# First feed-forward step with tokens in rows, and a new order of the work around the output projection

**Trace summary.** The page is one execution under the profiler, slowest core; times in us unless marked ns, Lnnn a source line. Parts: engine busy times, 40 slices in busy tenths (PEclk is TensorE's granted clock), DMA queues, the critical chain, the costliest instruction groups (busy, mean ns, idle before and its releaser), DMA issues.

```text
span 162.5 us, 3009 instructions; the slowest of 8 cores (159.0 to 162.5 us)
## 1 busy us (share of the span) xinstructions
PE 154.1 (95%) x1253; PEld 122.2 (75%) x1253; DVE 116.0 (71%) x164; ACT 83.7 (51%) x111; POOL 41.2 (25%) x37
## 2 busy tenths in 40 slices
PE   7949899999999999999998999999999999999993
PEld 2416777768568776656564799999889999988883
DVE  0378557989983669679858795987597979689332
ACT  0255977286446996697403797533495530430200
POOL 4121872969999930000001100000000000000000
PEclk9995999999999999999999999999999999999999
DMA  4899999900096002930049900194420000000003
GB/s 130 128 252 343 372 274 293 271 24 2 3 272 245 0 4 48 345 129 4 0 138 267 373 0 4 21 317 178 141 121 0 0 4 0 0 2 0 4 0 129
DMA packets 6077, 19.66 MB, mean 121 GB/s; under 512 B 816, under 2 KB 1072, under 8 KB 5808
## 3 DMA queue, kind: packets, MB, share of 16 engines
q1 hardware_dynamic: 5440, 18.48, 36.2%
q10 hardware_dynamic: 624, 0.99, 2.2%
HBM read 18.95 MB, written 0.52 MB: 120 GB/s over the span
## 4 chain that ended last, share of the span: by engine, by line
PE 77%; DVE 8%; ACT 5%; DMA 5%; POOL 1%; issue 1%; SPq 0%; DVEq 0%
PE quad L571 8%; DVE neg_max L892 6%; DMA y<-x_in 5%; PE quad L575 4%; PE quad L549 4%; PE last L554 4%; PE quad L554 4%; PE last L550 4%; PE quad L550 4%; PE last L549 4%; PE bank L274 3%; PE bank L422 3%; PE quad L403 3%; PE bank L275 3%; PE bank L276 3%; PE quad L353 2%
## 5 line engine op out<-in xcount | busy, mean ns | idle before, releaser
L892 DVE TENSOR_REDUCE neg_max<-quad 128x4 f32<-128x2048 f32 x8 | 18.3, 2293 | 2.8 <-PE quad L353 2.7
L672 ACT ACTIVATE gu_hi<-gu_raw 128x1024 fp32r<-128x1024 f32 x16 | 16.2, 1050 | 0.0
L461 PE MATMUL last<-warm 128*128 128x512 bf16 x45 | 14.1, 458 | 1.0 <-POOL warm L599 1.0
L640 POOL TENSOR_TENSOR gu_lo<-gu_raw,gu_hi 128x1024 fp32r<-128x1024 f32 x6 | 14.2, 2401 | 0.0
L612 POOL TENSOR_TENSOR rstd<-var_eps,neg_half 128x1 f32<-128x1 f32 x6 | 3.6, 593 | 38.4 <-DVE var_eps L862 38.4
L818 ACT ACTIVATE h_abs<-h 128x512 f32<-128x512 f32 x8 | 5.1, 632 | 15.5 <-DVE h L1039 15.5
L909 DVE TENSOR_TENSOR gu_lo<-gu_raw,gu_hi 128x1024 fp32r<-128x1024 f32 x10 | 11.8, 1217 | 1.6 <-ACT gu_hi L672 1.6
L549 PE MATMUL quad<-xn2T_hi,gu_hi 128*128 128x256 f32 x48 | 12.1, 285 | 0.0
L550 PE MATMUL last<-xn2T_hi,gu_lo 128*128 128x256 f32 x48 | 12.0, 283 | 0.0
L550 PE MATMUL quad<-xn2T_hi,gu_lo 128*128 128x256 f32 x48 | 12.0, 283 | 0.0
L549 PE MATMUL last<-xn2T_hi,gu_hi 128*128 128x256 f32 x48 | 12.0, 283 | 0.0
(11 more groups left out here) (180 smaller groups left out, 433.2 us busy)
## 6 DMA issues: line engine op xcount, KB each, us to landing
gu_raw<-w_gu_in SPq DMA_DIRECT2D x16, 512.0 KB, 6.9
dn_raw<-w_down_in SPq DMA_DIRECT2D x8, 512.0 KB, 5.7
wqk_raw<-w_qk_in SPq DMA_DIRECT2D x3, 512.0 KB, 12.5
wv_raw<-w_v_in SPq DMA_DIRECT2D x1, 1024.0 KB, 13.4
wo_raw<-w_o_in SPq DMA_DIRECT2D x1, 1024.0 KB, 22.4
x_other<-x_in ACTq DMA_DIRECT2D x2, 256.0 KB, 6.1
y<-x_in SPq DMA_DIRECT2D x2, 256.0 KB, 6.0
wqk_raw<-w_qk_in SPq DMA_DIRECT2D x2, 256.0 KB, 11.1
```

The lines of the kernel that those rows point to most:

```text
L461: nc.tensor.matmul(bank[:], warm[:], warm[:].unsqueeze(1).to_broadcast([P, 4, P]), start=True, stop=True)
L640: nc.gpsimd.tensor_tensor(piece(WLO, s, p), piece(RAW, s, p), piece(WHI, s, p).bitcast(F32), ALU.subtract).then_inc(lo_done[s, *p], 1)
L672: return nc.scalar.activation(dst, src, ACT.Copy)
L892: nc.vector.tensor_reduce(neg_max[:, g, t, 0:P:HD], quad[:], AX.X, ALU.max, negate=True)\
```

**Old kernel.**

| what | value |
|---|---|
| time, median of 3 (range) | 163.76 us (163.53 to 164.65) |
| the profiled execution: its time / span of its slowest core | 164.3 us / 162.5 us |
| spans of the eight cores | 159.0 to 162.5 us |
| busy: PE, PEld, DVE, ACT, POOL | 154.1, 122.2, 116.0, 83.7, 41.2 us |
| share of the chain that ended last: PE, DVE, ACT, DMA | 77%, 8%, 5%, 5% |
| mean granted TensorE clock of the slowest core | 0.989 |

**Computes.**

```python
x = x + attn(layernorm(x))            # lora_linear for q, k, v, o; softmax(q k^T * SCALE) v
z = layernorm(x)
h = silu(z @ w_gate) * (z @ w_up)     # (4, 512, 2048)
g = h.reshape(B, S, I // 4, 4)
_, idx = top_k(abs(g), 2)             # keep 2 of each 4
h_sparse = (g * mask(idx)).reshape(B, S, I)
x = x + h_sparse @ w_down
```

**Patch.**

- `last_sums` adds the last batch's probabilities first and the folded sum last, and stands ahead of the last `weigh`.
- The output projection is made tile by tile of 128 tokens, all groups of one tile and then all of the next; before, group 0 stood ahead of the last `weigh`.
- VectorE writes oT_hi of the last group ahead of oT_lo of the last but one, and normalises both token tiles itself (before, ScalarE did tile 0). The second tile's transposes stand behind the first matmuls of the feed-forward.
- In the first feed-forward step the tokens are stationary (128 at a time) and the weights move, 512 columns in each matmul, so h has tokens on the partitions. Its mask is made in that layout, and TensorE transposes h (eight 128 x 128 blocks) in the middle of the second step's `gate_up`; then `down(0)` uses it as before.
- Low parts of later weights move to other places on VectorE and ScalarE, and fewer filler matmuls are issued.

The mask's own instructions keep their number and sizes and are left out here.

```diff
-WARM_UP, WARM_LN, WARM_LN_MID, WARM_LN_LATE = 20, 8, 2, 2
+WARM_UP, WARM_LN, WARM_LN_LATE = 20, 3, 3
...
-        ps_oproj, ps_ln2, ps_last_sums = banks[2:4], (banks[6], banks[7], banks[5]), banks[0]
+        ps_oproj, ps_ln2, ps_last_sums = banks[2:4], banks[6:8], banks[0]
         ps_gu = ((banks[0], banks[1]), (banks[4], banks[5]), (banks[6], banks[7]))
+        ps_hT = (banks[4], banks[5])
...
-                pe.wait_ge(added, 2 * (G - 1) + 1)
-                tiles = [p_fold[:]] + [probs[:, (BATCHES_OF_SCORES - 1) % RING, :, i * Q:(i + 1) * Q] for i in range(KH)]
+                pe.wait_ge(exp_done, 2 * BATCHES_OF_SCORES)
+                tiles = [probs[:, (BATCHES_OF_SCORES - 1) % RING, :, i * Q:(i + 1) * Q] for i in range(KH)] + [p_fold[:]]
                 for i, src in enumerate(tiles):
+                    if i == KH:
+                        pe.wait_ge(added, 2 * (G - 1) + 1)
                     for j in range(GH):
                         mm = nc.tensor.matmul(ps_last_sums[j * HD:(j + 1) * HD, Q:2 * Q], ones[:, 0:HD], src[:, j, :],
                                               start=i == 0, stop=i == KH)
                 mm.then_inc(sum_ready, 1)
...
-            def project_o(g, tokens=range(QT)):
-                pe.wait_ge(oT_hi_done, g + 1)
-                if g == 0:
-                    pe.wait_ge(w_lo_done["o"], 2)
-                for t in tokens:
-                    at = slice(t * P, (t + 1) * P)
+            def project_o(t):
+
+                at = slice(t * P, (t + 1) * P)
+                for g in range(G):
+                    if t == 0:
+                        pe.wait_ge(oT_hi_done, g + 1)
+                        if g == 0:
+                            pe.wait_ge(w_lo_done["o"], 2)
                     for w_part in (wo_hi, wo_lo):
                         nc.tensor.matmul(ps_oproj[t][:], oT_hi[:, g, at], w_part[:, g, :],
                                          start=g == 0 and w_part is wo_hi, stop=False)
                     if t == 0:
                         pe.wait_ge(oT_lo_done, g + 1)
                     mm = nc.tensor.matmul(ps_oproj[t][:], oT_lo[:, g, at], wo_hi[:, g, :], start=False, stop=g == G - 1)
-                    if g == G - 1:
-                        mm.then_inc(oproj_ready, 1)
+                mm.then_inc(oproj_ready, 1)
...
-            project_o(0)
+            last_sums()
             weigh(BATCHES_OF_SCORES - 1)
-            last_sums()
-            project_o(1)
-            project_o(2, (0,))
-            project_o(G - 1, (0,))
-            project_o(2, (1,))
-            project_o(G - 1, (1,))
-            keep_warm(WARM_LN, banks[4])
-            for i, (chunks, at) in enumerate(LN2_PARTS):
-                pe.wait_ge(xn_ready, TT + i + 1)
-                for c in range(chunks.start, chunks.stop):
-                    mm = nc.tensor.transpose(ps_ln2[i][:, (c - chunks.start) * P:(c - chunks.start + 1) * P],
-                                             xn2[:, at.start // P, c * P:(c + 1) * P], ident[:])
+            for t in range(QT):
+                project_o(t)
+            keep_warm(WARM_LN, banks[5])
+
+            def transpose_x2(t):
+                pe.wait_ge(xn_ready, TT + t + 1)
+                for c in range(KT):
+                    mm = nc.tensor.transpose(ps_ln2[t][:, c * P:(c + 1) * P], xn2[:, t, c * P:(c + 1) * P], ident[:])
                 mm.then_inc(ln_ready, 1)
-                if i == 0:
-                    keep_warm(WARM_LN_MID, banks[4])
-            keep_warm(WARM_LN_LATE, banks[4])
-
-            def gate_up(s, i):
+
+            def first_gate_up(t, part):
+
+                at = slice(t * P, (t + 1) * P)
+                dst = ps_gu[t][part][:].rearrange("p (j n) -> p j n", j=J)
+                w_hi_k = [gu_hi[0][:, :, part, k * P:(k + 1) * P] for k in range(KT)]
+                w_lo_k = [gu_lo[0][:, :, part, k * P:(k + 1) * P] for k in range(KT)]
+                if part == 0:
+                    pe.wait_ge(ln_hi_done, TT + t + 1)
+                    if t == 0:
+                        for p in GU_PIECES:
+                            pe.wait_ge(lo_done[0, *p], 1)
+                for k in range(KT):
+                    nc.tensor.matmul(dst, xn2T_hi[:, k, at], w_hi_k[k], start=k == 0, stop=False)
+                    nc.tensor.matmul(dst, xn2T_hi[:, k, at], w_lo_k[k], start=False, stop=False)
+                if part == 0:
+                    pe.wait_ge(ln_done, TT + t + 1)
+                for k in range(KT):
+                    mm = nc.tensor.matmul(dst, xn2T_lo[:, k, at], w_hi_k[k], start=False, stop=k == KT - 1)
+                mm.then_inc((gate_ready, up_ready)[part], 1)
+
+            def transpose_h(t):
+                pe.wait_ge(h_kept, 2)
+                for j in range(J):
+                    mm = nc.tensor.transpose(ps_hT[t][:, j * P:(j + 1) * P], h_rows[:, t, j, :], ident[:])
...
+                mm.then_inc(hT_ready, 1)
...
+            def gate_up(s, i, parts=range(2)):
                 n = PAIRS * s + i
-                if n == 0:
-                    pe.wait_ge(ln_hi_done, TT + len(LN2_PARTS))
+                if n == 2 * PAIRS:
+
+                    pe.wait_ge(hT_hi_done, QT)
+                    pe.wait_ge(hT_lo_done, QT)
...
+            transpose_x2(0)
+            keep_warm(WARM_LN_LATE, banks[5])
+            first_gate_up(0, 0)
+            transpose_x2(1)
+            first_gate_up(0, 1)
+            first_gate_up(1, 0)
+            first_gate_up(1, 1)
+            gate_up(1, 0)
+            gate_up(1, 1, (0,))
+            for t in range(QT):
+                transpose_h(t)
+            gate_up(1, 1, (1,))
+            down(0)
+            gate_up(2, 0)
+            gate_up(2, 1)
+            gate_up(3, 0)
+            gate_up(3, 1)
...
-            act.wait_ge(x2_kept, 1)
-            normalise_act(TT, xn2[:, 0, :], y[:, 0, :], 1)
-            for i, (chunks, at) in enumerate(LN2_PARTS):
-                act.wait_ge(ln_ready, TT + i + 1)
-                hi_of(xn2T_hi[:, chunks, at], ln2_part(i)).then_inc(ln_hi_done, 1)
+
+            for t in range(QT):
+                act.wait_ge(ln_ready, TT + t + 1)
+                hi_of(xn2T_hi[:, :, t * P:(t + 1) * P], ln2_part(t)).then_inc(ln_hi_done, 1)
             for p in DN_PIECES:
                 hi_part(0, p)
-            for p in GU_PIECES[0:2]:
-                hi_part(2, p)
             for s in range(SB):
                 gate(s, 0)
+                if s == 0:
+                    hi_part(2, GU_PIECES[0])
                 size(s, 0)
                 if s == 0:
-                    for p in GU_PIECES[2:]:
+                    for p in GU_PIECES[1:3]:
                         hi_part(2, p)
-                    for p in DN_PIECES:
-                        hi_part(1, p)
                 if s == 2:
                     hi_part(3, DN_PIECES[0])
                 gate(s, 1)
                 size(s, 1)
                 if s == 0:
+                    hi_part(2, GU_PIECES[3])
+                    for p in DN_PIECES:
+                        hi_part(1, p)
                     hi_part(2, DN_PIECES[0])
                 if s == 1:
                     for p in GU_PIECES:
...
+                if s == 0:
+                    for t in range(QT):
+                        act.wait_ge(hT_ready, t + 1)
+                        hi_of(hT_hi[0][:, :, t * P:(t + 1) * P], ps_hT[t][:].rearrange("p (j n) -> p j n", j=J))\
+                            .then_inc(hT_hi_done, 1)
+                    continue
...
             normalise_o(G - 2)
-            oT_lo_part(G - 2)
             normalise_o(G - 1)
             dve.wait_ge(o_normed, G)
+
+            dve.wait_ge(oT_hi_done, G - 1)
             nc.vector.tensor_scalar(oT_hi[:, G - 1, :], o_norm[:, (G - 1) % 2, :], bias[:, 2, G - 1:G], None, ALU.add)\
                 .then_inc(oT_hi_done, 1)
+            oT_lo_part(G - 2)
             oT_lo_part(G - 1)
             dve.wait_ge(residual_step, QT)
-            for t in range(QT):
+
+            def add_residual(t):
                 dve.wait_ge(oproj_ready, t + 1)
                 nc.vector.tensor_tensor(y[:, t, :], ps_oproj[t][:], y[:, t, :], ALU.add).then_inc(x2_kept, 1)
                 dve.wait_ge(x2_kept, t + 1)
                 x_stats(TT + t, y[:, t, :])
 
-            dve.wait_ge(xn_ready, TT + 1)
-            for cols in (slice(0, D // 2), slice(D // 2, D)):
-                normalise(TT + 1, xn2[:, 1, cols], y[:, 1, cols])
-            for i, (chunks, at) in enumerate(LN2_PARTS):
-                dve.wait_ge(ln_hi_done, TT + i + 1)
-                nc.vector.tensor_tensor(xn2T_lo[:, chunks, at], ln2_part(i), xn2T_hi[:, chunks, at].bitcast(F32), ALU.subtract)\
+            def ln2_lo(t):
+                at = slice(t * P, (t + 1) * P)
+                dve.wait_ge(ln_hi_done, TT + t + 1)
+                nc.vector.tensor_tensor(xn2T_lo[:, :, at], ln2_part(t), xn2T_hi[:, :, at].bitcast(F32), ALU.subtract)\
                     .then_inc(ln_done, 1)
+
```

(135 more changed lines are left out.)

**Forecast.** TensorE was taken to bound the kernel from the first gate/up matmul at 91.64 us, after a serial VectorE, GpSimd and ScalarE stretch. Terms -2.9 + 0.5 - 0.5 + 1.0, plus 0.2 for waits, gave -1.7: 162.0 us, between 161.0 and 163.6.

**Effect.** New time over old: 0.9838, so faster.

| kernel | median, us | ratio to before, 95% interval |
|---|---|---|
| before | 164.26 (6 runs, 163.53 to 164.65) | 1 |
| changed | 161.70 (6 runs, 160.46 to 162.21) | 0.9838 [0.9803, 0.9872] |

The change makes the kernel 1.6% faster, between 1.3% and 2.0%: by that ratio 2.7 us of 164.26 (the two medians lie 2.56 us apart), where 1.7 us were forecast. The three runs known beforehand gave 163.76 for before; with three more it is 164.26. From the ratios in this document those runs are left out in which the cores of one die took over 1% longer than the other's at a lower granted clock: two of the 31 runs of the kernel before that belong to the experiments, and one of ten of a kernel there.

The account below looks back on a forecast made before the run.

Parts of the forecast that it names:

- The forecast's sum: From the first feed-forward step's start to the down products: -2.9 + 0.5 - 0.5 + 1.0, about -1.9 us.
- The residual of tile 0 starts 1.6 us earlier: Ahead of layer norm: sums before the last weighing let tile 0's residual start near 84.0 us in place of 85.65.
- Normalising on VectorE: In tile 0's layer norm: saves about 0.3 us more, moving its transposes from 89.33 to 87.4 us.
- The first gate/up matmul near 88.7: Start of the first feed-forward step: waits for one tile alone, near 88.7 in place of 91.64 us, 2.9 us earlier.
- tile 1's transposes: In the first feed-forward step: they now stand inside it and add 0.5 us.
- wider matmuls: In the first feed-forward step: 48 matmuls of 0.23 us (11.0) replace 96 at 0.12 (11.5), -0.5 us.
- the transposes of h: On TensorE, ahead of the down products: they add 1.0 us.
- 0.2 more allowed for waits: At the mask's thin margin: 0.2 us allowed for waits, turning about -1.9 into -1.7 us.
- The mask, "a thin margin": Before the transposes of h: h complete at about 108.1 us, TensorE asking near 108.9.
- The strongest way to end slower: Weights in 128-column pieces make 48 matmuls 0.32 us each, adding 4.3: about 166.4 us; slower by over 1% had chance 0.10.

**Why the prediction was right.**

The measured 161.7 us lie in the forecast range (161.0 to 163.6), in the forecast direction, and the mechanism was the one argued. The gain was undersized: 1.7 us forecast, 2.7 measured (2.1 to 3.2 by the interval). That 162.0 and 161.7 lie so close is partly luck, as the kernel before rose from 163.76 to 164.26 with three more runs. Distances below are counted from the end of the last exponential, which both kernels reach with the same work, and are medians of the eight cores.

**Main cause.** The first feed-forward step starts on one tile of 128 tokens, while the rest of the other tile's layer norm runs beside its matmuls, and that first tile is ready 1.5 us sooner. The start can be read from the tile that it waits for. Before, it came 4.25 us behind the residual of tile 1 (8.77 to 13.02); in the changed kernel it comes 4.44 us behind the residual of tile 0 (5.50 to 9.94). With the second tile's transposes put back ahead of the first gate/up matmul, and everything else of the change kept, the time was 0.9982 of the kernel before [0.9939, 1.0024], and the `down` products began 1.48 us later than in the changed kernel, out of a gain of 2.32. With the work around the output projection put back instead (the last sums behind the last weighing, the output products and VectorE in their old order), they began 1.51 us later.

**The halves need each other.** The forecast's sum went through the start after one tile, so it had this in it without saying it. The new order around the output projection alone moves tile 0's residual by 1.53 us, but the last of tile 1's output products ends only 0.2 us earlier, the first gate/up matmul still comes 4.27 us behind tile 1's residual (8.15 to 12.42), and `down(0)` moved by 0.61; the time was 0.9998 [0.9967, 1.0030]. Tokens in rows with the start on one tile, and the old order around the output projection, moved it by 0.81 (0.9986 [0.9953, 1.0018]). Together they moved it by 2.32, 0.90 more than the two alone.

**The residual of tile 0 starts 1.6 us earlier.** Held: 1.52. Putting the last sums ahead of the weighing brings 0.75 of it; with the sums put back the time was 0.9913 of before, against 0.9838. TensorE then stood idle for 0.49 us in front of an output product of the third group of heads, waiting for its oT_lo, which VectorE writes behind the last group's oT_hi.

**Normalising on VectorE, forecast to save about 0.3 us.** Undersized: 0.57. From tile 0's residual to its transposes took 3.69 us in the two kernels in which ScalarE normalises that tile (before, and the new order around the output projection alone), and 3.09 to 3.13 us in the four in which VectorE does.

**The first gate/up matmul near 88.7, 2.9 us earlier.** It came at 88.72 on the slowest core, and 3.08 us earlier counted from the last exponential: 1.52 from the residual, 0.57 from the normalising and 1.00 from no longer waiting for the second tile. That the clock time fits to 0.02 us is partly luck: this core's last exponential ended 0.15 us later than on the core that the forecast was read from.

**What the rows cost on TensorE.** Forecast +0.5 for tile 1's transposes, -0.5 for wider matmuls, +1.0 for the transposes of h, with 0.2 more allowed for waits: +1.2. Measured +0.79 (the stretch from first gate/up matmul to `down(0)` took 23.93 us in place of 23.14). Where no transposes stood among them, the 48 wide matmuls took 10.99 us (90.62 to 101.61), 0.23 each, in place of 11.62 for 96 (91.65 to 103.27): -0.63. With tile 1's transposes among them they took 11.55 us (88.72 to 100.27): +0.56. The eight transposes of h took 0.79 us (108.90 to 109.69) and 0.08 of pace behind them: +0.87. So the largest miss is the 0.2 us for waits, which did not come, and then 0.13 each for the wide matmuls and the transposes of h. The Trainium skill, TensorE: Matmul & The Clock Gate, section Part 4: PE-mode transpose, gives about 275 ns for one transpose of 128 x 128 bf16 values in a kernel; this trace has 272 ns for each of the eight, on float32, but back to back they cost little more than a third of that, and the pace is what enters a sum.

**The mask, "a thin margin".** Held, with a little more room: h was complete at 107.99 and TensorE asked at 108.90 (108.1 and 108.9 forecast).

**The strongest way to end slower** was that weights in pieces of 128 columns would slow the moving operand to 0.32 us. It did not: 0.23 us, as for the contiguous 512 columns of the down products, on the same clock of 1.00. The Trainium skill, same page, section Back-to-back issue gap, has two figures for 512 columns, 131 ns sustained and 216 ns for an isolated gap; the trace, at 0.23 us in a dense stream, is near the second and disagrees with the first.

**What is left of the difference.** The forecast's 1.7 against 2.3 counted from the last exponential is 0.2 at the start and 0.4 in the second stage. The rest, 2.3 against the measured 2.7, lies inside the interval of the ratio, and the runs' clocks point at how it can come about. In both kernels the runs in which some core has a mean granted clock of 0.99 or less are about 1 us longer than the others. The kernel before had such a core in 23 of 29 runs taken beside the experiments (median 164.46 us, against 163.43 in the other six), the changed kernel in 2 of 6 (162.20 against 161.28). Like compared with like, the gain is 2.3 and 2.2 us, from few runs. The clocks of all six runs of before in the table of times are not on record, so this share of the 2.7 us stays an inference.

**What to carry to other kernels.**

When a reduction over a row (a layer norm) stands between two matmul stages, look at which tile the first matmul behind it waits for. Making the first tile earlier is worth only what it brings the last tile, while that matmul needs the last one; letting it start on one tile is worth little while the first tile is late: here 0.6 and 0.8 us alone, 2.3 together. A layout that costs TensorE 0.8 us more can pay for itself if it opens that overlap.

Where TensorE takes turns with VectorE through small operations, check each wait in program order after any reordering: the wait that binds may be one step earlier than the one the reordering was meant for.

**What the runs showed of the hardware.**

The cores' start-up differs more than this change is worth. The end of the last exponential fell between 75.0 and 78.8 us on the cores of the two kernels, with the same work ahead of it. In the changed kernel's slowest core TensorE idled 2.6 us, until 11.74 us, and its granted clock was 0.66 over the next stretch (a mean of the two levels, 1.2 and 2.4 GHz); another core had 1.00 there. The windows of cores 7 and 5 (us in the window, then busy time with instructions of PE, PEld, DVE, ACT and POOL, granted clock, DMA share, GB/s):

```profile
12.00:16.00 4.00, 4.00 (x20) 2.93 (x20) 3.32 (x6) 1.99 (x5) 0.78 (x1) 0.66 1.03 349
```

```profile
12.00:16.00 4.00, 3.05 (x19) 1.85 (x19) 3.49 (x9) 3.30 (x7) 1.02 (x3) 1.00 1.04 400
```

In the six profiles of this case, eight of the 48 cores had a granted clock of 0.57 to 0.76 in this window; in each of them TensorE had stood idle for 1.9 to 3.0 us in one piece before. In five of the six profiles the slowest core is one of them, and in the sixth one of them ties with the slowest at 160.6 us. Idle time of that length did not always bring it: two cores of the kernel with tokens in rows and the old order around the output projection had stood idle for 2.69 and 2.75 us and show 1.00.

A time of the slowest of eight cores carries this spread. The two halves of the change, worth 0.6 and 0.8 us by the cores' own timelines, show no difference that their intervals could tell from 1 (ratios of 0.9998 and 0.9986, medians 0.3 and 0.8 us below before); 0.6 us would be a ratio of 0.9963, just outside the first interval, [0.9967, 1.0030], so for that half the timelines and the whole times agree only roughly. Read from a common event behind the start-up, the distances to the start of `down(0)` agree over eight cores within 0.1 us.
